# Two edits in the message stage of a graph network: attributes weighted ahead and added by VectorE, gamma and x1 over two groups at a time

## The chip, the cores and the metric

One core of one Trainium2 chip. The metric is the device time of one execution in microseconds, as the median of several runs. Engines are named TensorE (PE; PEld is its weight load), VectorE (DVE), ScalarE (ACT), GpSimd (POOL) and SyncE (SP, whose queue issues most DMAs).

## The reference

50000 nodes with 128 features, 25000 edges sorted by their target, all float32. Two graph layers are computed one after the other, each with a residual and a layer norm:

```python
# layer 0: two rounds of a sum over edges and a two-layer perceptron
agg = segment_sum(x[src], dst); h = relu(relu((x + agg) @ W1 + b1) @ W2 + b2)   # twice
x1 = layernorm(x + h)
# layer 1: gated messages
gate_logits = e[src] @ Ws + bs + (e[dst] @ Wd + bd) + (a @ Wa + ba)
msg = sigmoid(gate_logits) * (e[src] @ Wm + bm)
agg = segment_sum(msg, dst)
upd = silu(concat([e, agg]) @ W1 + b1) @ W2 + b2
out = layernorm(e + (layernorm(e + upd) * gamma + beta))
```

with e = x1 and a the edge attributes (25000 x 128).

## The kernel before

Nodes are worked on in 98 groups of 512 (128 partitions x J = 4 rows), edges in 49 tiles of 512; one tile goes with one pair of groups. There are three stages, A, B and C, each a loop written out once per engine, with semaphores between the engines. Every engine works through its own program in order.

**Stage A** (`gin` with `norm` false) does the first round of layer 0 for one group a step. GpSimd gathers the rows of x at the edges' sources, TensorE sums them with selection matrices (L855), and two layers follow (L864, L875). In every second step TensorE also multiplies one tile of attributes with Wa (L878 to L885): the tile arrives as attT (features on the partitions, 4 x 128 edges), and four products with a piece of attT as the stationary operand give a bank with edges on the partitions. ScalarE copies it to SBUF (L1032), SP stores it as `weighed` (L1273).

**Stage B** is the second round with the first layer norm; it stores x1. The diff touches in it only the buffer xin, eight tensors that become slices of one.

**Stage C** (`step_c` on each engine) is the message layer. A step handles one pair of groups and, three pairs ahead, one tile of edges.

- TensorE (L888 to L965), in this order: transposes of the gathered rows of the tile's sources and targets (L940); the first layer of the pair's first group (L903, and L917, which sums the messages with the selection matrices); transposes of the second group's nodes (L897); the gate's logits in bank 3, which are four transposes of the weighed attributes (L948), Ws (L950) and Wd (L952); the message product Wm (L953); the second layer of the first group (L926, L928); the first layer of the second group; node transposes; the message through W1g (L962); the second layer of the second group (L926, L928), which waits for ScalarE's hidden activation of that group.
- ScalarE (L1045 to L1103): copies of the transposed ends (L1080); the final normalisation of an older group (L1001); the hidden activation (L1055) and node copy (L1059) of the pair's groups; tanh of the logits into `gate` (L1088) and half the message (L1090); then, once the scale chain is done, the normalisation of the last pair (L1073) in eight pieces of 128, six of them ahead of the second group's hidden activation and two behind it; last the copy of the message rows (L1103).
- VectorE (L722 to L772): the second layer's result plus its residual for the last pair's second group (L730) and its statistics (L572, `row_stats`, two operations); selection matrices for the next pair (L565, `build`); gamma (L758) and x1 (L761) for each of the two groups of the pair before the last, in place in y2; statistics of the first of these groups (`second_stats(0)`); `scales.end()`; the message as gate times half message (L768); the index of a later tile (L556); statistics of the other group; the sum and statistics of the present pair's first group.

The layer norm's scale comes from a chain of 13 small operations (`Scales`, L600 to L613, ended by `off`, L607), each of which waits for the one before. The program puts them one at a time between other operations: `scales.go()` issues the next link, `build` calls it between its pieces, and `scales.end()` issues whatever links are left. A pair has seven selection pieces (three and four), so one link ahead of the builds and seven in them are out before gamma begins.

- SP (L1308 to L1350), in order: store of a tile's message rows, loads of message blocks, loads of xin for the pair two ahead (these wait for `y2`), load of weighed attributes into attT four tiles later in the same buffer (waits for `logits`), stores of the output.
- GpSimd gathers the edges' ends, eight gathers a step, once VectorE has written the tile's index.

Of the kernel before, what the change touches and what calls it, by code (L numbers as in the profile page):

```python
# [8 lines left out]
ALU = mybir.AluOpType  # L9
ACT = mybir.ActivationFunctionType  # L10
AX = mybir.AxisListType

N, D, E = 50000, 128, 25000
# [4 lines left out]
P = 128  # L18
J = 4
GROUP = P * J  # L20
GROUPS = -(-N // GROUP)
BODY = 8
ROUNDS = GROUPS // BODY
SLOTS = 4
# [22 lines left out]
UNITS = BODY // 2  # L47
# [91 lines left out]
def gnn_kernel(nc, t, out):  # L139

    ctx = ExitStack()
    with ctx:
        def sb(name, shape, dt=F32):
            return ctx.enter_context(nc.sbuf_tensor(name, shape, dt))
# [4 lines left out]
        def sems(stage, names):  # L149
            return {n: sem(f"{stage}_{n}") for n in names.split()}  # L150
# [13 lines left out]
        o = 0  # L164
# [12 lines left out]
        ident = consts[:, o:o + P]  # L177
# [39 lines left out]
        bias = {n: sb(f"col_{n}", [D, 1]) for n in cols}  # L217
# [17 lines left out]
        b2a = sb("b2a", [P, 1, D])  # L235


        xin = [sb(f"xin{u}", [P, J, D]) for u in range(BODY)]
        xres = [sb(f"xres{u}", [P, J, D]) for u in range(BODY)]
        xsrc = sb("xsrc", [P, 2 * PER_SUPER, D])  # L240
        esrc = [sb(f"esrc{u}", [P, J, D]) for u in range(UNITS)]
# [43 lines left out]
        def by_j(b):  # L285
            return b[:, :].rearrange("p (j q) -> p j q", j=J)
# [5 lines left out]
        def layer_sems(name, names, outs=SLOTS):  # L292
# [4 lines left out]
        A = {**layer_sems("a", GIN + " y"), "x": x, "w1": weights["W1a"], "b1": bias["b1a"], "w2": weights["W2a"], "norm": False, "any": False, "no": 0, "banks": 2, "sels": 2}  # L297
        B = {**layer_sems("b", GIN + " y stats chain normed", outs=BODY), "res": slot_sems("b_res", BODY),
             "x": h1, "w1": weights["W1b"], "b1": bias["b1b"], "w2": weights["W2b"], "b2": brow_bf["b2b"], "norm": True, "any": False, "no": 1, "banks": SLOTS, "sels": 2}
        C = {"name": "c", "outs": SLOTS, **sems("c", "index built edgeT edges logits gatemm half msgT msgmm msg xT xTs sumT aggT w1 hid w2 y "  # L300
                                      "stats chain normed wb y2 stats2 out"),
             "in": slot_sems("c_in", UNITS), "res": slot_sems("c_res", UNITS), "gathered": slot_sems("c_gathered", UNITS), "att": slot_sems("c_att", UNITS),
             "msgs": slot_sems("c_msgs", UNITS), "blocks": slot_sems("c_blocks"), "stored": slot_sems("c_stored"), "x": x1, "any": False, "no": 2, "sels": SLOTS}
# [22 lines left out]
        def upto(r, u):  # L326

            return r * BODY + u + 1
# [26 lines left out]
        def unit_upto(r, u):  # L355
            return r * UNITS + u + 1

        def member(pair, i):
            return (pair[0], 2 * pair[1] + i)
# [92 lines left out]
        def _(dve):  # L452
# [269 lines left out]
            def step_c(C, r, u):  # L722
# [29 lines left out]
                        build(member(after, i), C, scales.go)  # L752
                        scales.go()
                if scaled:
                    for i in range(2):
                        g = member(scaled, i)
                        dve.wait_ge(C["normed"], upto(*g))
                        v.tensor_tensor(y2[:, g[1]], y2[:, g[1]], gamma[:].to_broadcast([P, J, D]), ALU.mult).then_inc(C["wb"], 1)  # L758
                        scales.go()
                        dve.wait_ge(C["wb"], upto(*g))  # L760
                        v.tensor_tensor(y2[:, g[1]], y2[:, g[1]], xin[g[1]][:], ALU.add).then_inc(C["y2"], 1)  # L761
                        scales.go()
                scales.go()
                second_stats(0)
                scales.end()
                if tile and not C["any"]:
# [29 lines left out]
        def _(pe):  # L796
# [49 lines left out]
            def gin(L):  # L846
                def step(r, u):
# [29 lines left out]
                    if group_at(r, u, 0) and (tile := weighed_at(r, u, L)):  # L877
                        s = tile[1]  # L878
                        pe.wait_ge(C["att"][s], 16 * (tile[0] + 1))
                        if not isinstance(r, int) or unit_number(*tile) >= 2:  # L880

                            pe.wait_ge(T["copied"], unit_number(*tile) - 1)
                        for j in range(J):
                            ins = te.matmul(by_j(banks[6 + s % 2])[:, j, :], attT[s][:, j, :], weights["Wa"][:], start=True, stop=True)
                        ins.then_inc(T["product"], 1)  # L885
                run(pe, step, 0, 2)

            def step_c(C, r, u):  # L888
# [54 lines left out]
                    first_layer(member(pair, 0), 0)  # L943
                    nodes(member(pair, 1))
                if tile:
                    pe.wait_ge(C["att"][tile[1]], 16 * (TILES_IN[tile[1]] + tile[0] + 1))
                    for j in range(J):
                        te.matmul(by_j(banks[3])[:, j, :], attT[tile[1]][:, j, :], ident, start=(j == 0), stop=False, is_transpose=True)  # L948
                    pe.wait_ge(C["edges"], unit_number(*tile) * 2 + 1)
                    te.matmul(by_j(banks[3]), weights["Ws"][:], srcT[:], start=False, stop=False)  # L950
                    pe.wait_ge(C["edges"], unit_number(*tile) * 2 + 2)
                    te.matmul(by_j(banks[3]), weights["Wd"][:], dstT[:], start=False, stop=True).then_inc(C["logits"], 1)  # L952
                    te.matmul(by_j(banks[0]), weights["Wm"][:], srcT[:], start=True, stop=True).then_inc(C["gatemm"], 1)  # L953
# [27 lines left out]
        def _(act):  # L981
# [63 lines left out]
            def step_c(C, r, u):  # L1045
# [38 lines left out]
                    nodes(member(pair, 1), 1)  # L1084
                normed_of(1)
                if tile:
                    act.wait_ge(C["logits"], unit_upto(*tile))
                    a.activation(gate[:], by_j(banks[3]), ACT.Tanh, bias=half_gate_bias[:, 0:1], scale=0.5)  # L1088
                    act.wait_ge(C["gatemm"], unit_upto(*tile))
                    a.activation(half_msg[:], by_j(banks[0]), ACT.Identity, bias=half_bm[:, 0:1], scale=0.5).then_inc(C["half"], 1)  # L1090
                first_normed(0, range(J))
# [140 lines left out]
        def _(sp):  # L1232
# [75 lines left out]
            def step_c(C, r, u):  # L1308
# [32 lines left out]
                if ahead and regular:  # L1341
                    q, s = unit_number(*ahead), ahead[1]
                    if not isinstance(r, int) or q >= UNITS:
                        sp.wait_ge(C["logits"], unit_upto(*ahead) - UNITS)
                    sp.dma_start(attT[s][:].rearrange("p j f -> p (j f)"), weighed[bass.ds(q * P, P), :]).then_inc(C["att"][s], 16)
                if old:
                    for i in range(2):
# [63 lines left out]
```

## Time and profile before

| | |
|---|---|
| median of 3 runs | 1401.41 us (1399.76 to 1401.45) |
| the profiled execution | 1398.49 us, span 1396.6 us |
| mean granted TensorE clock | 0.974 |
| busy, share of the span | PE 89%, PEld 71%, DVE 77%, ACT 69%, POOL 66% |
| stages, by the timeline | A from about 50 us, B from about 400 us, C from about 770 us to the end |
| instructions | 31897 |

The span is the time from the first to the last instruction in the profile of one execution; the execution's own time has about 2 us more around it. Busy times of ScalarE, VectorE and TensorE are those of their instructions, which overlap a little where one begins before the one before has ended. A row of a timeline gives the start and duration in us, the engine, the line of the kernel, the operation, its output and inputs, how many instructions are merged into it, and in brackets how long the engine stood idle before it and what it waited for.

### The profile page before, as it was taken

What the parts mean: (1) busy time and instruction counts of PE and PEld (TensorE: products, weight loads), DVE (VectorE), ACT (ScalarE), POOL (GpSimd) and SP (SyncE); (2) the same over time, 40 slices, a digit from 0 to 9 for tenths busy, and PEclk for the clock granted to TensorE, in tenths of its full rate; (3) what the DMA queues carried; (4) which work ended last, traced back from release to release, by engine and by line L of the source; (5) the groups of instructions that cost most, each with busy time, mean ns of one, the idle gap of its engine ahead of it and who ended that gap; (6) DMA issues with size and microseconds to landing.
All of it is one profiled execution on the core that took longest, in us unless ns stands there. A gap on an engine that the chain in (4) does not pass through costs nothing.

```text
span 1396.6 us, 31897 instructions
## 1 busy us (share of the span) xinstructions
PE 1246.8 (89%) x7663; PEld 995.3 (71%) x7663; DVE 1079.6 (77%) x3966; ACT 963.6 (69%) x2060; POOL 928.5 (66%) x958
## 2 busy tenths in 40 slices
PE   0599999999969999999996599999999999999972
PEld 0487777778857787777775377777777777777751
DVE  5466666666638999999999158888888888888876
ACT  0144444444425777777777368999999999999986
POOL 5577777777747777777776777776666666666100
PEclk9999999999979999999998799999999999999995
DMA  5398888889758888888885466666666666666531
GB/s 81 121 324 277 286 276 285 276 284 278 237 180 270 272 274 271 266 275 269 275 273 176 139 199 200 218 213 214 211 210 211 213 208 212 214 208 216 163 121 73
DMA packets 212362, 313.19 MB, mean 224 GB/s; under 512 B 47658, under 2 KB 84336, under 8 KB 212310
## 3 DMA queue, kind: packets, MB, share of 16 engines
q1 hardware_dynamic: 169302, 250.06, 53.3%
q0 software_dynamic: 30400, 62.37, 17.2%
q10 hardware_dynamic: 12608, 0.20, 0.6%
q8 instruction: 16, 0.26, 0.1%
q14 instruction: 36, 0.29, 0.1%
HBM read 210.05 MB, written 102.45 MB: 224 GB/s over the span
## 4 chain that ended last, share of the span: by engine, by line
PE 60%; DMA 11%; issue 9%; DVE 9%; POOL 6%; ACT 3%; DVEq 1%; POOLq 0%; ACTq 0%; SPq 0%
PE bank L855 8%; PE bank L917 6%; PE bank L928 6%; POOL xsrc L1124 6%; PE bank L903 6%; PE bank L864 5%; DMA xsrc<-h,index 5%; DMA xsrc<-in_x,index 5%; PE bank L875 4%; PE bank L940 3%; PE bank L962 3%; PE bank L950 3%; PE bank L952 3%; PE bank L953 3%; PE bank L897 3%
## 5 line engine op out<-in xcount | busy, mean ns | idle before, releaser
L1124 POOL DMA_INDIRECT xsrc<-h,index x270 | 266.5, 987 | 95.3 <-issue 68.6
L1001 ACT ACTIVATE outt<-ysum,off,rstd 128x128 f32<-128x128 f32 x784 | 322.8, 489 | 3.9 <-DVE off L607 3.9
L1124 POOL DMA_INDIRECT xsrc<-in_x,index x270 | 256.9, 951 | 94.2 <-issue 69.8
L565 DVE TENSOR_SCALAR sel<-consts,dst_local 128x188 f32<-128x188 f32 (+6 forms) x1026 | 293.7, 314 | 0.1
L855 PE MATMUL bank<-sel,xsrc 128*128 128x188 f32 (+6 forms) x1368 | 229.2, 307 | 55.4 <-DMA xsrc<-in_x,index 30.2
L1124 POOL DMA_INDIRECT esrc<-x,tile_index x196 | 186.4, 951 | 101.8 <-issue 54.1
L855 PEld LDWEIGHTS bank<-sel,xsrc 128*128 128x128 f32 x1368 | 207.0, 193 | 64.7 <-issue 48.5
L1124 POOL DMA_INDIRECT edst<-x,tile_index x196 | 200.3, 1022 | 64.3 <-issue 58.9
L572 DVE BATCH_NORM_STATS2 stats<-ysum 128x6 f32<-128x256 f32 x588 | 222.3, 420 | 3.4
L1016 ACT ACTIVATE hid<-bank,col_b1a 128x512 f32<-128x512 f32 x98 | 67.4, 687 | 171.0 <-PE bank L864 171.0
L1073 ACT ACTIVATE ysum<-ysum,off,rstd 128x128 f32<-128x128 f32 x392 | 161.5, 483 | 18.9 <-DVE off L607 17.8
L679 DVE TENSOR_TENSOR hT<-bank,xin 128x512 f32<-128x512 f32 x98 | 67.8, 692 | 136.4 <-PE bank L855 136.4
L917 PEld LDWEIGHTS bank<-sel,xsrc 128*128 128x128 f32 x684 | 109.9, 191 | 48.0 <-issue 47.3
L875 PEld LDWEIGHTS bank<-W2a,hid 128*128 128x128 f32 x784 | 102.8, 191 | 46.5 <-issue 46.4
L1016 ACT ACTIVATE hid<-bank,col_b1b 128x512 f32<-128x512 f32 x98 | 67.3, 687 | 95.1 <-PE bank L864 93.6
L875 PEld LDWEIGHTS bank<-W2b,hid 128*128 128x128 f32 x784 | 103.2, 192 | 34.9 <-issue 32.1
L928 PEld LDWEIGHTS bank<-W,hid 128*128 128x128 f32 x784 | 105.1, 195 | 18.5 <-issue 15.2
L730 DVE TENSOR_TENSOR ysum<-bank,xin 128x512 f32<-128x512 f32 x98 | 67.0, 684 | 65.3 <-PE bank L928 65.3
L917 PE MATMUL bank<-sel,xsrc 128*128 128x188 f32 (+5 forms) x684 | 110.7, 301 | 0.0
L928 PE MATMUL bank<-W,hid 128*128 128x128 f32 x784 | 105.2, 278 | 0.0
L864 PE MATMUL bank<-hT,W1a 128*128 128x512 f32 x196 | 103.4, 610 | 0.0
L875 PE MATMUL bank<-W2b,hid 128*128 128x128 f32 x784 | 103.3, 274 | 0.0
(137 smaller groups left out, 2386.8 us busy)
## 6 DMA issues: line engine op xcount, KB each, us to landing
xin<-in_node_tiles SPq DMA_DIRECT2D x98, 256.0 KB, 4.4
xin<-h SPq DMA_DIRECT2D x98, 256.0 KB, 2.9
xres<-in_x SPq DMA_DIRECT2D x98, 256.0 KB, 3.6
xin<-x SPq DMA_DIRECT2D x98, 256.0 KB
h<-outt SPq DMA_DIRECT2D x97, 256.0 KB
x<-outt SPq DMA_DIRECT2D x97, 256.0 KB
out_dram<-outt SPq DMA_DIRECT2D x97, 256.0 KB
xsrc<-msgs SPq DMA_DIRECT2D x270, 64.0 KB
```

What stands on the lines that cost most here:

```text
L565: last = v.tensor_scalar(sel[u % L["sels"]][:, :, r0:r1], local_node[:, :, q0:q0 + r1 - r0], goes_to, None, ALU.is_equal)
L572: last = v.bn_stats(stats[:, t, :], values[:, 2 * t:2 * t + 2, :].rearrange("p e d -> p d e"))
L855: last = te.matmul(acc[:, :, r0:r1], xsrc[:, ring(u, n), :], sel[u % 2][:, :, r0:r1], start=(r0 == 0), stop=(not L["norm"] and r1 == P))
L864: te.matmul(by_j(banks[2 + s]), L["w1"][:], hT[s][:], start=True, stop=True).then_inc(L["mm1"], 1)
L875: last = te.matmul(acc[:, j, :], hid[s][:, j, :], L["w2"][:], start=not L["norm"], stop=(not L["norm"] or j == J - 1))
L903: te.matmul(acc, weights["W1x"][:], hT[i][:], start=True, stop=False)
L917: ins = te.matmul(acc[:, :, r0:r1], xsrc[:, ring(g[1], n), :], sel[g[1] % SLOTS][:, :, r0:r1], start=False, stop=(r1 == P))
L928: ins = te.matmul(acc[:, j, :], hid[i][:, j, :], weights["W2"][:], start=False, stop=(j == J - 1))
L1001: last = a.activation(outt[u % L["outs"]][:, j, :], value[:, j, :], ACT.Identity, bias=ln["off"][:, c:c + 1], scale=ln["rstd"][:, c:c + 1])
L1016: a.activation(hid[s][:], by_j(banks[2 + s]), ACT.Relu, bias=L["b1"][:, 0:1]).then_inc(L["hid"], 1)
L1073: ins = a.activation(y2[:, g[1], j, :], y[:, g[1] % SLOTS, j, :], ACT.Identity, bias=LN[u % 2]["off"][:, c:c + 1], scale=LN[u % 2]["rstd"] ...
L1124: g.indirect_dma_start(dest, None, rows, bass.IndirectOffsetOnAxis(ap=index, axis=0)).then_inc(done, 16)
```

## The change

In stage A the attributes are multiplied with Wa as the stationary operand and the whole tile attT as the moving one, so that the product has features on the partitions. In stage C the four transposes of the weighed attributes go; TensorE's logits hold only the products with Ws and Wd, and VectorE adds the attributes to them (bank 3 plus attT, into `gate`). ScalarE's tanh then reads `gate` in place and waits for the new semaphore `whole`; SP's load of the next attributes into the same buffer waits for it too. Gamma and x1 of a pair's two groups become one operation each over both groups, for which the eight buffers xin become slices of one tensor. The calls of `scales.go()` around them change with them: five before, three after.

```diff
--- before.py
+++ after.py
@@ -235,7 +235,8 @@
         b2a = sb("b2a", [P, 1, D])
 
 
-        xin = [sb(f"xin{u}", [P, J, D]) for u in range(BODY)]
+        xin_all = sb("xin_all", [P, BODY, J, D])
+        xin = [xin_all[:, u] for u in range(BODY)]
         xres = [sb(f"xres{u}", [P, J, D]) for u in range(BODY)]
         xsrc = sb("xsrc", [P, 2 * PER_SUPER, D])
         esrc = [sb(f"esrc{u}", [P, J, D]) for u in range(UNITS)]
@@ -297,7 +298,7 @@
         A = {**layer_sems("a", GIN + " y"), "x": x, "w1": weights["W1a"], "b1": bias["b1a"], "w2": weights["W2a"], "norm": False, "any": False, "no": 0, "banks": 2, "sels": 2}
         B = {**layer_sems("b", GIN + " y stats chain normed", outs=BODY), "res": slot_sems("b_res", BODY),
              "x": h1, "w1": weights["W1b"], "b1": bias["b1b"], "w2": weights["W2b"], "b2": brow_bf["b2b"], "norm": True, "any": False, "no": 1, "banks": SLOTS, "sels": 2}
-        C = {"name": "c", "outs": SLOTS, **sems("c", "index built edgeT edges logits gatemm half msgT msgmm msg xT xTs sumT aggT w1 hid w2 y "
+        C = {"name": "c", "outs": SLOTS, **sems("c", "index built edgeT edges logits whole gatemm half msgT msgmm msg xT xTs sumT aggT w1 hid w2 y "
                                       "stats chain normed wb y2 stats2 out"),
              "in": slot_sems("c_in", UNITS), "res": slot_sems("c_res", UNITS), "gathered": slot_sems("c_gathered", UNITS), "att": slot_sems("c_att", UNITS),
              "msgs": slot_sems("c_msgs", UNITS), "blocks": slot_sems("c_blocks"), "stored": slot_sems("c_stored"), "x": x1, "any": False, "no": 2, "sels": SLOTS}
@@ -752,15 +753,20 @@
                         build(member(after, i), C, scales.go)
                         scales.go()
                 if scaled:
-                    for i in range(2):
-                        g = member(scaled, i)
-                        dve.wait_ge(C["normed"], upto(*g))
-                        v.tensor_tensor(y2[:, g[1]], y2[:, g[1]], gamma[:].to_broadcast([P, J, D]), ALU.mult).then_inc(C["wb"], 1)
-                        scales.go()
-                        dve.wait_ge(C["wb"], upto(*g))
-                        v.tensor_tensor(y2[:, g[1]], y2[:, g[1]], xin[g[1]][:], ALU.add).then_inc(C["y2"], 1)
-                        scales.go()
-                scales.go()
+                    b = member(scaled, 1)
+                    both = slice(b[1] - 1, b[1] + 1)
+                    dve.wait_ge(C["normed"], upto(*b))
+                    v.tensor_tensor(y2[:, both], y2[:, both], gamma.rearrange("p (o j) d -> p o j d", o=1).to_broadcast([P, 2, J, D]), ALU.mult).then_inc(C["wb"], 1)
+                    scales.go()
+                if tile and not C["any"]:
+                    dve.wait_ge(C["att"][tile[1]], 16 * (TILES_IN[tile[1]] + tile[0] + 1))
+                    dve.wait_ge(C["logits"], unit_upto(*tile))
+                    v.tensor_tensor(gate[:], by_j(banks[3]), attT[tile[1]][:], ALU.add).then_inc(C["whole"], 1)
+                    scales.go()
+                if scaled:
+                    dve.wait_ge(C["wb"], unit_upto(*scaled))
+                    v.tensor_tensor(y2[:, both], y2[:, both], xin_all[:, both], ALU.add).then_inc(C["y2"], 2)
+                    scales.go()
                 second_stats(0)
                 scales.end()
                 if tile and not C["any"]:
@@ -880,9 +886,7 @@
                         if not isinstance(r, int) or unit_number(*tile) >= 2:
 
                             pe.wait_ge(T["copied"], unit_number(*tile) - 1)
-                        for j in range(J):
-                            ins = te.matmul(by_j(banks[6 + s % 2])[:, j, :], attT[s][:, j, :], weights["Wa"][:], start=True, stop=True)
-                        ins.then_inc(T["product"], 1)
+                        te.matmul(by_j(banks[6 + s % 2]), weights["Wa"][:], attT[s][:], start=True, stop=True).then_inc(T["product"], 1)
                 run(pe, step, 0, 2)
 
             def step_c(C, r, u):
@@ -943,11 +947,8 @@
                     first_layer(member(pair, 0), 0)
                     nodes(member(pair, 1))
                 if tile:
-                    pe.wait_ge(C["att"][tile[1]], 16 * (TILES_IN[tile[1]] + tile[0] + 1))
-                    for j in range(J):
-                        te.matmul(by_j(banks[3])[:, j, :], attT[tile[1]][:, j, :], ident, start=(j == 0), stop=False, is_transpose=True)
                     pe.wait_ge(C["edges"], unit_number(*tile) * 2 + 1)
-                    te.matmul(by_j(banks[3]), weights["Ws"][:], srcT[:], start=False, stop=False)
+                    te.matmul(by_j(banks[3]), weights["Ws"][:], srcT[:], start=True, stop=False)
                     pe.wait_ge(C["edges"], unit_number(*tile) * 2 + 2)
                     te.matmul(by_j(banks[3]), weights["Wd"][:], dstT[:], start=False, stop=True).then_inc(C["logits"], 1)
                     te.matmul(by_j(banks[0]), weights["Wm"][:], srcT[:], start=True, stop=True).then_inc(C["gatemm"], 1)
@@ -1084,8 +1085,8 @@
                     nodes(member(pair, 1), 1)
                 normed_of(1)
                 if tile:
-                    act.wait_ge(C["logits"], unit_upto(*tile))
-                    a.activation(gate[:], by_j(banks[3]), ACT.Tanh, bias=half_gate_bias[:, 0:1], scale=0.5)
+                    act.wait_ge(C["whole"], unit_upto(*tile))
+                    a.activation(gate[:], gate[:], ACT.Tanh, bias=half_gate_bias[:, 0:1], scale=0.5)
                     act.wait_ge(C["gatemm"], unit_upto(*tile))
                     a.activation(half_msg[:], by_j(banks[0]), ACT.Identity, bias=half_bm[:, 0:1], scale=0.5).then_inc(C["half"], 1)
                 first_normed(0, range(J))
@@ -1341,7 +1342,7 @@
                 if ahead and regular:
                     q, s = unit_number(*ahead), ahead[1]
                     if not isinstance(r, int) or q >= UNITS:
-                        sp.wait_ge(C["logits"], unit_upto(*ahead) - UNITS)
+                        sp.wait_ge(C["whole"], unit_upto(*ahead) - UNITS)
                     sp.dma_start(attT[s][:].rearrange("p j f -> p (j f)"), weighed[bass.ds(q * P, P), :]).then_inc(C["att"][s], 16)
                 if old:
                     for i in range(2):
```

## Rows read from the trace of the kernel before

**Rows 1.** Busy time by stretch: span, PE, PEld, DVE, ACT, POOL, PEclk, DMA share, GB/s

```profile
150.00:250.00 100.00, 94.81 (x613) 79.65 (x612) 62.21 (x190) 43.69 (x73) 75.78 (x80) 1.00 0.88 281
1100.00:1200.00 100.00, 99.97 (x609) 77.40 (x608) 87.89 (x304) 95.74 (x215) 67.55 (x69) 1.00 0.68 216
```

**Rows 2.** Chain that ended last, 1000 to 1060 us: shares, and one piece

```profile
by line: PE bank L917 16.0%; PE bank L928 15.4%; PE bank L903 15.1%; PE bank L940 9.7%; PE bank L962 7.4%; PE bank L897 7.4%; PE bank L950 7.2%; PE bank L952 7.2%; PE bank L953 7.2%; PE bank L926 3.9%; PE bank L948 3.6%; issue 0.0%
...
1003.72 0.44 PE bank L948 x4
```

**Rows 3.** Waits, 900 to 1250 us: us in total, times, longest

```profile
DVE ysum L730 <- PE bank L928: 33.9, 30, 1.3
```

**Rows 4.** Timeline of VectorE in stage C: first and last step, and its gamma

```profile
826.18 0.69 DVE L730 TENSOR_TENSOR ysum<-bank,xin 128x512 f32<-128x512 f32 x1 [2.42 <-PE bank L928]
...
1337.48 0.69 DVE L730 TENSOR_TENSOR ysum<-bank,xin 128x512 f32<-128x512 f32 x1 [1.43 <-PE bank L928]
...
1341.11 0.68 DVE L758 TENSOR_TENSOR ysum<-ysum,gamma 128x512 f32<-128x512 f32 x1
```

**Rows 5.** Timeline of one step of stage C, all engines

```profile
1012.07 0.69 DVE L730 TENSOR_TENSOR ysum<-bank,xin 128x512 f32<-128x512 f32 x1 [1.17 <-PE bank L928]
...
1016.02 0.68 DVE L758 TENSOR_TENSOR ysum<-ysum,gamma 128x512 f32<-128x512 f32 x1
...
1016.27 1.02 PE L952 MATMUL bank<-dstT,Wd 128*128 128x512 f32 x2
...
1016.62 0.16 DVE L613 SCALAR_TENSOR_TENSOR rstd<-rest,rstd 128x16 f32<-128x16 f32 x1
...
1016.73 0.69 DVE L761 TENSOR_TENSOR ysum<-ysum,xin 128x512 f32<-128x512 f32 x1
...
1017.34 0.17 DVE L609 TENSOR_TENSOR rest<-rstd 128x16 f32<-128x16 f32 x1
...
1018.75 0.17 DVE L613 SCALAR_TENSOR_TENSOR rstd<-rest,rstd 128x16 f32<-128x16 f32 x1
...
1018.96 0.17 DVE L607 SCALAR_TENSOR_TENSOR off<-stats,rstd 128x16 f32<-128x16 f32 x1
...
1019.05 0.76 DVE L572 BATCH_NORM_STATS2 stats<-ysum 128x6 f32<-128x256 f32 x2
...
1019.17 2.42 ACT L1073 ACTIVATE ysum<-ysum,off,rstd 128x128 f32<-128x128 f32 x6 [0.29 <-DVE off L607]
...
1019.72 0.68 DVE L768 SCALAR_TENSOR_TENSOR msgT<-gate,half_msg 128x512 f32<-128x512 f32 x1
...
1021.49 0.67 ACT L1055 ACTIVATE hid<-bank,b_x 128x512 f32<-128x512 f32 x1
...
1023.65 0.69 DVE L730 TENSOR_TENSOR ysum<-bank,xin 128x512 f32<-128x512 f32 x1 [1.11 <-PE bank L928]
```

**Rows 6.** Timeline where a step of stage C ends, all engines

```profile
1045.02 0.66 ACT L1055 ACTIVATE hid<-bank,b_x 128x512 f32<-128x512 f32 x1
...
1045.73 0.39 PE L926 MATMUL bank<-brow_all,ones_bf 65*128 65x512 bf16 x1
...
1047.06 0.69 DVE L730 TENSOR_TENSOR ysum<-bank,xin 128x512 f32<-128x512 f32 x1 [1.00 <-PE bank L928]
```

**Rows 7.** Groups of VectorE by form, 900 to 1250 us: busy us, mean ns

```profile
L758 DVE TENSOR_TENSOR ysum<-ysum,gamma 128x512 f32<-128x512 f32 x61 | 41.7, 683 | 0.0
...
L609 DVE TENSOR_TENSOR rest<-rstd 128x16 f32<-128x16 f32 x90 | 15.1, 168 | 0.0
```

**Rows 8.** Groups by line, stage A, 100 to 350 us

```profile
L884 PE MATMUL bank<-Wa,attT 128*128 128x128 f32 x296 | 39.1, 275 | 0.0
```

**Rows 9.** Waits of TensorE, stage A, 100 to 350 us

```profile
PE bank L855 <- DMA xsrc<-in_x,index: 13.6, 18, 1.3
```

**Rows 10.** Timeline of TensorE near the end of stage C

```profile
1347.31 0.61 PE L926 MATMUL bank<-brow_all,ones_bf 65*128 65x512 bf16 x1 [3.71 <-ACT hid L1055]
1347.71 1.92 PE L928 MATMUL bank<-W,hid 128*128 128x128 f32 x8
```

## The prediction

> **What bounds the kernel now.** The diff touches one step of the first stage and, in the third stage, the step of a pair of groups, so I first asked for busy time by stretches [rows 1]. In 150 to 250 us (first stage) TensorE is busy 94.81 of 100 us; in 1100 to 1200 us (third stage) it is 99.97, with ScalarE at 95.74 and VectorE at 87.89. So the third stage looks like TensorE's, but two other engines are close behind, and busy shares don't say whether they are tied to it in a ring.
>
> The chain that ended last, over 60 us of the third stage, holds nothing but TensorE lines [rows 2]; the four transposes of the attributes (L948) are one piece of 0.44 us. The waits of the same stage show the other side: VectorE idles at the start of its step until TensorE's second layer (L928) is done, 33.9 us in 30 steps [rows 3], 1.13 us each. That is the slack of VectorE's part, if nothing else depends on it.
>
> Then the length of a step. L730 with an idle time in front of it is the first operation of VectorE's step (the sum of the last pair's second group). It comes at 826.18 and, 44 steps later, at 1337.48 [rows 4]: 511.30/44 = 11.62 us a step. The row that the whole argument needs is one step in order of time [rows 5], the one from 1012.07 to 1023.65, because it shows a **ring**: VectorE's sum (1012.07) leads to the statistics, the builds of the selections, gamma and x1 and between them the links of the scale chain, up to off (L607), which ends at 1019.13. ScalarE, which has idled 0.29 us for it, starts the first six normalisations (L1073) 0.04 us later. Behind them in its program stands the hidden activation of the second group (L1055, 2.32 us after their start). TensorE's second layer waits for that, and VectorE's next step waits for the second layer. How fast the ring can close is seen where TensorE itself waited for the activation [rows 6]: it ended at 1045.02 + 0.66 = 1045.68, TensorE began L926 at 1045.73, and VectorE's next step began at 1047.06, 1.38 us after the activation.
>
> So the ring of the step shown is 7.06 (from 1012.07 to the end of off) + 0.04 + 2.32 + 0.67 + 1.38 = 11.47 us, against 11.62 us a step. Two bounds lie 0.15 us apart, and the change shortens one and lengthens the other.
>
> **The change, part by part.**
>
> *Removed from TensorE:* the four transposes, 0.44 us a step [rows 2]. Its own work falls to 11.62 - 0.44 = 11.18 us.
>
> *Two operations for four.* A 128x512 operation of VectorE lets the next start after 0.60 us (L758 to the link behind it, 1016.02 to 1016.62), and the one after that link starts 0.11 us later [rows 5]. No operation of 1024 elements is in the trace. The slope from L609 (16 elements, 168 ns) to L758 (512, 683 ns) is 515/496 = 1.04 ns an element [rows 7], so 512 more cost 0.53 us: 1.13 us to the next start, 1.22 us to the end. The other bound is two narrow ones, 2 x 0.69 = 1.38 us to the end. I take the slope, since both rows are of the same kind of operation.
>
> *Added:* logits plus attributes, 128x512 with one side from PSUM. L730 is that form, and the price is that of L761, 0.61 us to the next start. It waits for the logits: L952 ends at 1017.29 in the step shown, 5.22 us into it, 0.44 us earlier without the transposes, so at 4.78. VectorE gets there at 3.95 + 1.13 + 0.11 = 5.19 us. No wait, with 0.4 us to spare.
>
> *Moved without being named so:* the links. One link is issued after each operation; the old order had 12 issued by the second x1 and the thirteenth, off, just behind it, ahead of the statistics (L572 starts at 1019.05, after off). The new order has only three places for links 9 to 11 (behind gamma, behind the new add, behind x1). The first statistics of the scaled pair then come, and only after them the last two links. The statistics now also wait for the wide x1 just issued.
>
> From the start of gamma to the end of off, new: 1.13 + 0.11 (gamma, link) + 0.61 + 0.11 (the add, link) + 1.22 + 0.04 (x1 to its end, and from a result to the operation that waits for it, as from 1018.75 + 0.17 to 1018.96) + 0.67 (statistics, 1019.05 to 1019.72) + 0.21 + 0.17 (link, off) = 4.27 us. Old: 1016.02 to 1019.13 = 3.11 us. So off comes **1.16 us later**, at 8.22 us, and the ring becomes 3.95 + 4.27 + 0.04 + 2.32 + 0.67 + 1.38 = **12.63 us**. TensorE, with 11.18 us of work, then waits some 1.4 us a step ahead of its second layer, and its saving is worth nothing.
>
> *ScalarE* can start the gate (L1088) after the new add, at 5.19 + 0.69 + 0.04 = 5.92 us, where before it could from 5.22. At 0.67 us each, as L1055 of the same size, it is done with it and with the half message by 7.3 us: 0.9 us earlier than off, so it idles and this wait costs nothing by itself. The order behind it is unchanged, so the normalisations and the hidden activation just follow off.
>
> *The queues.* On SP the attribute load now waits for the new add (5.8 us), but ahead of it in the queue stand the two node loads that wait for x1 (now 7.13 us for both), so the new wait is over when it is reached. The first node load starts some 1.8 us later than before; what it brings is transposed near the end of the next step. POOL gets its indices about 1.16 us later in a step that is 1.0 us longer; it is busy 67.55 of 100 us [rows 1]. Both cost nothing, and without this cover a late load would stop TensorE at the transposes of L897 and L940.
>
> *First stage:* per pair eight passes of L884 (296 rows for 37 tiles, 275 ns each) become two passes of 512 columns [rows 8]. The eight take 39.1/37 = 1.06 us, two passes of 128x512 take 1.02 us (as L952 in rows 5): at most 0.04 x 49 = 2 us, at least nothing, where gathers and not TensorE set the pace. I take -1.0.
>
> *Ends of the third stage:* in the two steps before the scaling begins TensorE stays the bound: -0.9. In the seven last steps without a tile the statistics stand ahead of off (+0.67) and two wide operations replace four narrow ones (-4 x 0.71 + 2 x 1.24 = -0.36): +0.31 each, and a link or two more: +2.5.
>
> Here the Trainium skill, "Perfetto Trace Analysis", section "Optimizing Scalar/DVE Operations", has a rule with two sides: grouping small operations helps a saturated engine, and an engine that is not saturated but causes bubbles on others is better served by splitting them. VectorE at 87.89 of 100 is the second kind. By the first side the step would gain 0.36 us, by the second it loses.
>
> **Sum.** 44 x (12.63 - 11.62) = +44.4; -0.9; +2.5; -1.0: +45.0 us. The profiled execution has a span of 1396.6 and a time of 1398.49 us, so 1443.5 us; the median of the three runs, 1401.41, stands 2.9 us above that execution, so **1446 us** for a median.
>
> **Rivals.**
> 1. *TensorE remains the bound and the rest hides.* For it: TensorE is all of the chain [rows 2], and VectorE idles 1.13 us a step [rows 3]. Then 46 steps gain 0.44 = 20.2, and the first stage 1.0: 1380 us. Against it: ScalarE already waits for off in the step shown, and the ring has 0.15 us to give, not 1.16. [...] Chance 0.08.
> 2. *It cancels:* the ring grows by no more than 0.2 us, because the wide operations are cheaper than the slope, or the ring closes faster than the one place that shows it. Then loss and gain meet within 0.2% (2.8 us, what a measurement of this kernel can tell from no change): 1401 us. Chance 0.04.
> 3. *Slower, and the clock falls too.* TensorE's new waits, 1.4 us a step, come 44 times in a row. In the first stage 18 waits of at most 1.3 us [rows 9] left the granted clock at 1.00 [rows 1]. After the wait of 3.71 us L926 and L928 took from 1347.31 to 1347.71 + 1.92, 2.32 us [rows 10], where they, with VectorE's start behind them, took 1045.73 to 1047.06 = 1.33 us [rows 6]: the lower of the clock's two levels (1.2 instead of 2.4 GHz). If it fell in every step, 44 x 0.99 = +44 us come on top: 1490 us. The rows show the high level beside waits of up to 1.3 us and the low one behind a wait of 3.71; 1.4 lies near the first. It decides if the granted clock of the third stage falls at all. Chance 0.06.
> 4. *The merging saves nothing:* the wide operations cost two narrow ones. Then 2 x 0.16 x 44 = +14 us on the forecast; that is inside its range.
>
> **How the numbers follow.** The forecast's case has 0.82. Its upper end is rival 4, 1460 us. Its lower end comes from the builds: without gathers beside them gamma starts 1341.11 - 1337.48 = 3.63 us into the step [rows 4] instead of 3.95; if the longer step moves the gathers off the builds, 44 x 0.32 = -14: 1432 us. I add 2 us on both sides for the ends and the first stage: 1430 to 1462. That leaves out the rivals 1 to 3, 0.18. Faster 0.08, same 0.04, slower 0.82 + 0.06 = 0.88.
>
> **What would show it.** Right: a step of about 12.6 us in the third stage; off starting after the statistics and some 8.05 us into VectorE's step; ScalarE idle about 1 us a step ahead of L1073; TensorE's L926 waiting for the hidden activation in nearly every step; a wide operation near 1.22 us; the new add without a wait. Wrong: TensorE still without gaps and a step near 11.2 us (rival 1), or half-clock matmuls in the middle of the stage (rival 3). The forecast fails most easily at the order of off against the statistics, which carries more than half of the 1.16 us.

## The result and the profile after

The changed kernel takes **1445.38 us** (median of 4 runs, 1444.21 to 1448.75) against 1401.43 us of the kernel before: a ratio of 1.0321, 95% interval 1.0305 to 1.0337. It is slower by 44 us; the forecast was 1446 us.

Busy time of the changed kernel by stretch (columns as in [rows 1]):

```profile
150.00:250.00 100.00, 95.18 (x520) 71.34 (x519) 61.97 (x189) 43.15 (x72) 75.76 (x80) 0.98 0.88 277
...
1100.00:1200.00 100.00, 91.67 (x529) 68.06 (x528) 84.64 (x281) 90.13 (x201) 68.92 (x65) 1.00 0.63 196
```

In the first stage the busy shares are much as they were. In the third, all three engines that do arithmetic are less busy than before: TensorE 91.67 for 99.97, VectorE 84.64 for 87.89, ScalarE 90.13 for 95.74. When none of the three is busier and the stage is longer, the place to look is where they wait for one another. The waits of the changed kernel, 900 to 1250 us (total us, times, longest):

```profile
DVE ysum L731 <- PE bank L932: 46.6, 28, 1.7
...
PE bank L930 <- ACT hid L1056: 29.8, 28, 1.3
ACT ysum L1074 <- DVE off L608: 28.0, 28, 1.0
...
PEld bank L944 <- ACT msgrow L1104: 6.6, 28, 0.2
...
ACT gate L1089 <- DVE gate L764: 0.8, 3, 0.4
```

Read as a circle: VectorE waits for the second layer (1.66 us a step), TensorE for the hidden activation (1.06), ScalarE for off (1.00), and off is VectorE's. Each of the three waits comes in each of the 28 steps. The new wait that the diff names, ScalarE's gate on the new add, comes to 0.8 us in all, in three of the steps.

One step of the changed kernel in order of time, all engines, to be laid beside [rows 5] and [rows 6]:

```profile
1020.87 0.69 DVE L731 TENSOR_TENSOR ysum<-bank,xin_all 128x512 f32<-128x512 f32 x1 [1.67 <-PE bank L932]
...
1024.67 1.22 DVE L759 TENSOR_TENSOR ysum<-ysum,gamma 128x1024 f32<-128x1024 f32 x1
...
1024.96 1.02 PE L953 MATMUL bank<-dstT,Wd 128*128 128x512 f32 x2
...
1026.02 0.69 DVE L764 TENSOR_TENSOR gate<-bank,attT 128x512 f32<-128x512 f32 x1
...
1026.71 1.22 DVE L768 TENSOR_TENSOR ysum<-ysum,xin_all 128x1024 f32<-128x1024 f32 x1
1026.74 0.72 ACT L1089 ACTIVATE gate<-gate,half_gate_bias 128x512 f32<-128x512 f32 x1
...
1027.96 0.76 DVE L573 BATCH_NORM_STATS2 stats<-ysum 128x6 f32<-128x256 f32 x2
...
1028.83 0.17 DVE L608 SCALAR_TENSOR_TENSOR off<-stats,rstd 128x16 f32<-128x16 f32 x1
...
1029.04 2.42 ACT L1074 ACTIVATE ysum<-ysum,off,rstd 128x128 f32<-128x128 f32 x6 [1.00 <-DVE off L608]
...
1031.37 0.67 ACT L1056 ACTIVATE hid<-bank,b_x 128x512 f32<-128x512 f32 x1
...
1032.09 0.39 PE L930 MATMUL bank<-brow_all,ones_bf 65*128 65x512 bf16 x1 [1.06 <-ACT hid L1056]
...
1033.41 0.69 DVE L731 TENSOR_TENSOR ysum<-bank,xin_all 128x512 f32<-128x512 f32 x1 [1.66 <-PE bank L932]
```

Off now stands behind the statistics (L573) and ends at 1029.00, 8.13 us into the step (7.97 to 8.49 in the 28 steps), where it ended 7.06 us into the step of [rows 5]. From there on the rows are the old ones: 0.04 to the normalisation, 2.33 to the hidden activation, 0.67 for it, 1.37 to VectorE's next step.

First and last such step of VectorE (compare [rows 4]):

```profile
832.28 0.69 DVE L731 TENSOR_TENSOR ysum<-bank,xin_all 128x512 f32<-128x512 f32 x1 [2.06 <-PE bank L932]
...
1384.35 0.69 DVE L731 TENSOR_TENSOR ysum<-bank,xin_all 128x512 f32<-128x512 f32 x1 [1.73 <-PE bank L932]
```

44 steps lie between them: (1384.35 - 832.28)/44 = 12.55 us a step against 11.62.

The new and widened operations, groups by form, 900 to 1250 us:

```profile
L768 DVE TENSOR_TENSOR ysum<-ysum,xin_all 128x1024 f32<-128x1024 f32 x28 | 34.1, 1219 | 0.0
L759 DVE TENSOR_TENSOR ysum<-ysum,gamma 128x1024 f32<-128x1024 f32 x28 | 34.1, 1218 | 0.0
L764 DVE TENSOR_TENSOR gate<-bank,attT 128x512 f32<-128x512 f32 x28 | 19.3, 689 | 0.9
```

### The profile page after: what moved, and what is told of

The parts are those of the page before. It is cut to its first block, busy times and chain, and to the rows that moved or that the text cites. A ratio compares the mean times of both kernels' runs of the same rounds, so it can differ in the third digit from the quotient of the medians.

```text
span 1446.9 us, 30952 instructions
## 1 busy us (share of the span) xinstructions
PE 1244.9 (86%) x7173; PEld 949.7 (66%) x7173; DVE 1098.3 (76%) x3917; ACT 969.2 (67%) x2060; POOL 962.1 (66%) x958
## 4 chain that ended last, share of the span: by engine, by line
PE 35%; DVE 21%; issue 16%; DMA 11%; ACT 11%; POOL 6%; DVEq 1%; ACTq 0%; POOLq 0%; SPq 0%
PE bank L861 8%; ACT ysum L1074 6%; POOL xsrc L1125 5%; PE bank L870 5%; DMA xsrc<-h,index 5%; PE bank L881 5%; DMA xsrc<-in_x,index 5%; DVE stats L573 4%; PE bank L932 3%; DVE ysum L768 3%; DVE sel L566 3%; ACT hid L1056 2%; PE bank L944 2%; PE bank L865 2%; DVE ysum L731 2%
## 5 line engine op out<-in xcount | busy, mean ns | idle before, releaser
L566 DVE TENSOR_SCALAR sel<-consts,dst_local 128x188 f32<-128x188 f32 (+6 forms) x1026 | 288.8, 310 | 0.0
L1125 POOL DMA_INDIRECT edst<-x,tile_index x196 | 228.3, 1165 | 63.9 <-issue 59.2
L1125 POOL DMA_INDIRECT esrc<-x,tile_index x196 | 190.6, 972 | 108.4 <-DVE tile_index L557 55.2
L573 DVE BATCH_NORM_STATS2 stats<-ysum 128x6 f32<-128x256 f32 x588 | 222.6, 420 | 3.4
L680 DVE TENSOR_TENSOR hT<-bank,xin_all 128x512 f32<-128x512 f32 x98 | 67.8, 692 | 138.8 <-PE bank L861 138.8
L731 DVE TENSOR_TENSOR ysum<-bank,xin_all 128x512 f32<-128x512 f32 x98 | 67.0, 684 | 87.4 <-PE bank L932 87.4
L881 PE MATMUL bank<-W2a,hid 128*128 128x128 f32 x784 | 105.1, 278 | 0.0
```

Source lines behind the costliest of these rows:

```text
L566: last = v.tensor_scalar(sel[u % L["sels"]][:, :, r0:r1], local_node[:, :, q0:q0 + r1 - r0], goes_to, None, ALU.is_equal)
L573: last = v.bn_stats(stats[:, t, :], values[:, 2 * t:2 * t + 2, :].rearrange("p e d -> p d e"))
L731: v.tensor_tensor(y[:, s], by_j(banks[6]), xin[g[1]][:], ALU.add).then_inc(C["y"], 1)
L881: last = te.matmul(acc[:, j, :], hid[s][:, j, :], L["w2"][:], start=not L["norm"], stop=(not L["norm"] or j == J - 1))
L1125: g.indirect_dma_start(dest, None, rows, bass.IndirectOffsetOnAxis(ap=index, axis=0)).then_inc(done, 16)
```

## The experiments

In all of them stage C's step is the distance of VectorE's first operation from its first full step to the one 44 steps later, divided by 44. Every ratio is to the kernel before, run on the same chip beside it. The edits are shown shortened: words in brackets and "..." stand for code that is left out.

| run | median us | ratio, 95% interval | first and last step, us | step, us |
|---|---|---|---|---|
| off_first | 1416.66 | 1.0115, 1.0098 to 1.0132 | 827.03, 1353.90 | 11.97 |
| only_merge | 1421.56 | 1.0152, 1.0135 to 1.0169 | 825.93, 1356.58 | 12.06 |
| only_att | 1411.87 | 1.0075, 1.0058 to 1.0092 | 829.68, 1352.41 | 11.88 |
| off_late | 1432.81 | 1.0213, 1.0194 to 1.0232 | 831.65, 1372.27 | 12.29 |
| wa_first | 1401.26 | 0.9997, 0.9984 to 1.0010 | | |
| x1_behind | 1405.29 | 1.0027, 1.0018 to 1.0037 | 831.75, 1349.96 | 11.78 |
| before_behind | 1392.60 | 0.9926, 0.9906 to 0.9947 | 829.74, 1336.99 | 11.53 |
| sum_ahead | 1390.59 | 0.9919, 0.9902 to 0.9935 | 829.66, 1335.19 | 11.49 |
| norm_behind | 1399.28 | 0.9994, 0.9984 to 1.0003 | 826.96, 1342.00 | 11.71 |
| norm_behind_b | 1416.69 | 1.0121, 1.0106 to 1.0137 | 826.81, 1360.68 | 12.13 |

### Order, merging and the add, one at a time

**off_first** changes the place of two links and nothing else:

```diff
-                second_stats(0)
                 scales.end()
+                second_stats(0)
```

> The changed kernel with the last links of the scale chain issued ahead of the statistics of the scaled pair instead of behind them; every operation stays. Theory (a ring through VectorE's chain, ScalarE's normalisation, the hidden activation and TensorE's second layer sets the step): from gamma's start to the end of off it falls from 4.31 to about 3.6 us, the step from 12.55 to about 11.85 us, so 1445 - 44 x 0.70 = 1415 us, and TensorE still waits for the hidden activation. Rival (the added operation itself, or its load on VectorE, is the cost, and order is nothing): 1445 us as before.

Measured 1416.66 us. One step of it on VectorE, from the sum to the next one:

```profile
1330.00 0.69 DVE L731 TENSOR_TENSOR ysum<-bank,xin_all 128x512 f32<-128x512 f32 x1 [1.08 <-PE bank L932]
...
1333.63 1.22 DVE L759 TENSOR_TENSOR ysum<-ysum,gamma 128x1024 f32<-128x1024 f32 x1
...
1337.30 0.17 DVE L608 SCALAR_TENSOR_TENSOR off<-stats,rstd 128x16 f32<-128x16 f32 x1
1337.39 0.76 DVE L573 BATCH_NORM_STATS2 stats<-ysum 128x6 f32<-128x256 f32 x2
...
1341.87 0.69 DVE L731 TENSOR_TENSOR ysum<-bank,xin_all 128x512 f32<-128x512 f32 x1 [1.08 <-PE bank L932]
```

Off starts ahead of the statistics and ends 1337.47 - 1330.00 = 7.47 us into the step (7.40 to 7.67 in the steps from 900 us on). 1445.38 - 1416.66 = 29 us of the 44 come back with the same operations, so what those operations cost VectorE is not the whole cause. The other 15 us stay because off still ends later than the 7.06 us of [rows 5], with the new add ahead of it.

**off_late** makes the same point from the other side, in the kernel before: all operations stay narrow and unmerged; only three of the five places for links go, so that the last three links fall behind the statistics.

```diff
                         v.tensor_tensor(y2[:, g[1]], ... gamma ...
-                        scales.go()
                         dve.wait_ge(C["wb"], upto(*g))
                         v.tensor_tensor(y2[:, g[1]], ... xin[g[1]][:] ...
                         scales.go()
-                scales.go()
                 second_stats(0)
```

> The kernel before with every operation, size and buffer as it was; only three of the five places for links around gamma and x1 are taken away, so that three links stand behind the statistics, as in the changed kernel. Ring theory: gamma to the end of off about 4.1 us instead of 3.11, the ring 3.93 + 4.1 + 4.41 = 12.45 us against 11.62 of TensorE: 1401 + 44 x 0.83 = 1438 us. Rival (what VectorE has to do counts, not the order): 1401 us.

Measured 1432.81 us, 12.29 us a step. Three small links behind the statistics instead of ahead of them cost 32 us, with no operation added anywhere. The rival that counts VectorE's work is out.

**only_merge** takes the two wide operations into the kernel before, with a link behind each:

```diff
+                    both = slice(b[1] - 1, b[1] + 1)
+                    v.tensor_tensor(y2[:, both], y2[:, both], gamma..., ALU.mult)
+                    scales.go()
+                    v.tensor_tensor(y2[:, both], y2[:, both], xin_all[:, both], ALU.add)
+                    scales.go()
```

> The kernel before with only gamma and x1 merged over two groups (two places for links instead of five); the attributes as before. Theory: TensorE's work stays 11.62 us a step, but three links now stand behind the statistics: gamma to the end of off about 3.76 us instead of 3.11, the ring 3.93 + 3.76 + 4.41 = 12.1 us, so 1401 + 44 x 0.48 = 1422 us. Rival (the added operation is the cost, merging only saves VectorE time): 1401 us or a little less.

Measured 1421.56 us, and in its waits ScalarE waits for off and TensorE for the activation, with no attribute touched. Merging does save: off_late has the same three links behind the statistics and is 1432.81 - 1421.56 = 11 us slower. But it takes away the gaps in which the links ran.

**only_att** keeps four narrow operations and puts the add between the groups, with five places for links:

```diff
+                for i in range(2):
+                    (gamma, go, x1, go for group i)
+                    if i == 0: gate = bank 3 + attT; scales.go()
                 scales.go()
                 second_stats(0)
```

> The changed kernel with gamma and x1 as four narrow operations again, the new add between the two groups, five places for links so that off is issued ahead of the statistics. Theory: gamma to the end of off about 3.6 us, the ring 3.84 + 3.61 + 4.40 = 11.85 us against 11.18 of TensorE: 1445 - 44 x 0.70 = 1415 us, slower than the kernel before although TensorE does less. Rival (only the merging and its order hurt): TensorE's saving shows, about 1382 us.

Measured 1411.87 us: slower than before although TensorE has four transposes less a step. The add by itself, in the ring, costs more than TensorE's 0.44 us are worth.

**wa_first** changes only the product of the first stage.

```diff
-                        for j in range(J):
-                            ins = te.matmul(by_j(banks[6 + s % 2])[:, j, :], attT[s][:, j, :], weights["Wa"][:], ...)
+                        te.matmul(by_j(banks[6 + s % 2]), weights["Wa"][:], attT[s][:], ...)
```

> The kernel before with only the product of the first stage changed to Wa as the stationary operand; the third stage still transposes it, so its logits take the attributes' product transposed and the output is not the reference's. The forecast's term for this part: -2 to 0 us, so 1399 to 1401 us. Rival (the first tiles of the third stage began 1 to 5 us later in the profiles of the kernels with this product than in those without): the product costs 1 to 5 us, 1402 to 1406 us.

Ratio 0.9997, 0.9984 to 1.0010, that is -2.2 to +1.4 us: the forecast's term can't be told from nothing, and all but the lowest part of the rival's 1 to 5 us is excluded. A later start of stage C doesn't come from the product alone: before_behind and only_merge both have the old product, and their steps start at 829.74 and at 825.93.

### Off out of the ring

**x1_behind** is the changed kernel with off ahead of x1, and x1 and the statistics behind the message.

```diff
                 gate = bank 3 + attT
+                scales.end()
                 x1 over both groups
-                second_stats(0)
-                scales.end()
                 msgT
+                second_stats(0)
                 second_stats(1)
```

> The changed kernel with x1 and both statistics of the scaled pair moved behind off and behind the message operation; every operation stays. Theory: off ends some 6.5 us into VectorE's step, the ring closes in about 10.9 us and no longer binds; TensorE's work (11.18 us) and ScalarE's (about 11.15 us) do: a step of 11.2 to 11.4 us, 1445 - 44 x 1.25 = 1390 us (1384 to 1398), faster than the kernel before. Rival (the added operation or the features-first product costs time by itself): above 1415 us.

Measured 1405.29 us: neither the theory's 1384 to 1398 nor the rival's 1415 and more. The waits of this run show what came next:

```profile
DVE ysum L731 <- PE bank L931: 19.7, 30, 0.7
PE bank L929 <- DVE ysum L731: 18.1, 30, 0.9
```

TensorE's second layer of the second group writes bank 6, which VectorE's sum of the first group (L731 at the end of its step) must have read before. Putting everything behind off made that sum late: a second ring, through another operation of the same engine. **sum_ahead** moves that sum in front of the statistics:

```diff
                 msgT
+                if pair:
+                    first_sum(member(pair, 0), other["stats"][:, 0, 0])
                 second_stats(0)
                 second_stats(1)
-                if pair:
-                    first_sum(member(pair, 0), other["stats"][:, 0, 0])
```

> The changed kernel with off ahead of x1, then x1, the message, the sum of the pair's first group, and the statistics of the scaled pair last. In the run with x1 behind off TensorE's second layer waited for that sum to free bank 6 (18.1 us in 30 steps). Theory: with the sum ahead of the statistics that wait goes, and ScalarE is next: the normalisation starts some 7.0 us into the step, 7.0 + 2.32 + 0.67 + 1.38 = 11.35 us a step against 11.62 before, so about 1389 to 1393 us, faster than the kernel before. Rival (VectorE, busy 92 of 100 us there, is the bound itself): a step of 11.6 to 11.8 us, 1401 to 1408 us.

Measured 1390.59 us, and the wait for the sum is gone from the list. This version has every operation of the changed kernel and is faster than both kernels, than the kernel before by 0.8%. The time lies in the range that was expected, but the step is 11.49 us and not the 11.35 of its sum.

**before_behind** does the same in the kernel before, whose TensorE work is untouched (off right behind the builds; gamma and x1, message, sum, statistics after it).

> The kernel before with off issued right behind the builds, then the four gamma and x1 operations, the message, the sum of the pair's first group, and the statistics last; TensorE's work stays. Ring theory: the ring closes in about 9.4 us, far below TensorE's 11.62 us, so nothing is gained: 1401 us, within 4 us. Rival (VectorE's chain also set the pace of the kernel before): clearly faster, 1390 us or less.

Measured 1392.60 us: outside what the theory said, though not as far as its rival. Busy time by stretch of this run, and then of sum_ahead:

```profile
1000.00:1200.00 200.00, 200.00 (x1224) 156.13 (x1223) 186.09 (x622) 191.70 (x433) 137.70 (x139) 1.00 0.69 215
```

```profile
1000.00:1200.00 200.00, 198.28 (x1150) 147.80 (x1149) 189.30 (x609) 194.29 (x435) 143.43 (x140) 1.00 0.68 216
```

With the ring out of the way TensorE is at 200.00 of 200 and a step takes 11.53 us, so the old mean of 11.62 held some 0.09 us of waiting. Two rows of the waits of the kernel before, 900 to 1250 us, that are gone here, add up to it:

```profile
PEld bank L940 <- ACT msgrow L1103: 2.0, 9, 0.2
...
PEld bank L926 <- ACT hid L1055: 0.7, 3, 0.3
```

That is 2.7 us in 30 steps. The copy of the message rows stands behind the hidden activation and the normalisations in ScalarE's program, and TensorE's transposes of the next tile reuse its bank. So a late off reaches TensorE by two ways, and in the kernel before more often by the message rows than by the activation that the ring was followed through.

In the profiled executions the shorter step is worth 511.30 - 507.25 = 4 us in the 44 steps. The rest is at the end of the stage, in steps without a tile: from the last of the 44 steps to the end of the span 1396.6 - 1337.48 = 59.1 us before, 1391.3 - 1336.99 = 54.3 us here. TensorE's waits for the activation there reach 3.71 us before [rows 10] and 1.01 us here, so the trace puts this gain down to the ring as well; no run shows it by itself.

Between sum_ahead and before_behind stands what the attributes' new way and the merging together are worth in this order: 2 us, with intervals that overlap. TensorE's 0.44 us are gone from its work there, yet the step fell by 0.04 us only. ScalarE is busy 194.29 of 200, and TensorE waits for it again: for the message rows in each of 30 steps (6.8 us in all, 900 to 1250 us), for the hidden activation in 19 (6.4 us).

**norm_behind** tried to relieve ScalarE in sum_ahead: the hidden activation first, four normalisations behind it and four behind the message rows. **norm_behind_b** is the same move in before_behind.

```diff
-                first_normed(0, range(J))
-                first_normed(1, range(2))
                 hidden(member(pair, 1), 1); nodes(member(after, 0), 0)
-                first_normed(1, range(2, J))
+                first_normed(0, range(J))
                 a.copy(msgrow ...)
+                first_normed(1, range(J))
```

> The run with the sum ahead of the statistics, and on ScalarE the normalisations of the last pair moved behind the second group's hidden activation (four behind it, four behind the message rows). In that run TensorE was busy 99.1 and ScalarE 97.3 of 100 us and a step took 11.50 us, though TensorE's own work is about 11.1. Theory: ScalarE's order holds it there (the hidden activation stands behind six normalisations that start 7.1 us into the step); with the activation ahead of them the step falls to 11.15 to 11.35 us, 1390.6 - 44 x 0.25 = 1380 us (1374 to 1386). Rival (ScalarE has too much to do, 11.1 us of work, and VectorE 10.9, so the order only moves its idle time): 1387 to 1395 us.

> The same move on ScalarE in the kernel before with gamma and x1 behind off, where TensorE was busy 100.0 of 100 us and its step took 11.53 us. Theory: TensorE's own work is the bound there, so the move gives nothing: 1392 us, within 4 us. Rival (the move helps whatever bounds, by the end of the stage for example): 1385 us or less.

Both missed, theory and rival: 1399.28 and 1416.69 us, both slower than where they came from. The waits of norm_behind:

```profile
ACT hid L1055 <- PE bank L920: 20.8, 30, 0.7
PEld bank L943 <- ACT msgrow L1101: 18.8, 30, 0.6
...
DVE msgT L772 <- ACT half_msg L1090: 14.0, 30, 0.7
```

The activation now waits for TensorE's first layer, with nothing put in the gap, and the message rows come so late that TensorE waits at the next tile's transposes, which reuse their bank. That is how the trace reads; no run took one of these waits away, so what each costs stays open.

## Why the prediction was right, and where it was not

- **The ring.** Forecast 12.63 us a step, measured 12.55; the effect 44 x (12.55 - 11.62) = 41 us against 44.4. Its pieces: off 8.13 us into the step shown (8.22 forecast), 0.04, 2.33, 0.67 and 1.37 us (0.04, 2.32, 0.67, 1.38). That the ring sets the step is shown by off_first and off_late, which move it by order alone.
- **The statistics ahead of off** were called the larger part of the delay. off_first bears it out: moving only these two links gives 12.55 - 11.97 = 0.58 us a step back.
- **The wide operation:** 1.22 us by the slope, 1.219 and 1.218 measured. The bound of two narrow ones (rival 4) is out.
- **The new add without a wait, 0.4 us to spare:** this step failed. In the step shown the logits end at 1024.96 + 1.02 = 1025.98 and the add starts at 1026.02, 5.15 us into the step: it waits for them. In 11 of the 28 steps from 900 to 1250 us it starts within 0.04 us of the logits' end, as here. In the step shown gamma starts after 3.80 us, not 3.95, and the logits come at 5.11 us, not 4.78. About half of that delay, 0.17 us, is TensorE's wait for the message rows at the head of its step (L944), which the forecast left out; 0.13 us are the sums of this step's messages, in eight pieces where the step of the forecast had six. The two errors nearly cancel, which was luck. They also speak against the forecast's lower end, quicker builds: in the last four of the 44 steps, without gathers beside the builds, gamma starts 3.63 to 3.77 us into the step, yet the add still starts at 5.07 to 5.22 us, and the steps take 12.46 and 12.61 us.
- **TensorE's saving worth nothing:** so it was, by the waits; no run has the new add with the transposes kept. TensorE waits 29.8/28 = 1.06 us a step for the activation, against 1.4 forecast, and 6.6/28 = 0.24 us for the message rows. The Trainium skill's "Perfetto Trace Analysis", section "Identifying the Most-Contended Engine", says to optimize the engine with the highest occupancy first, and to judge TensorE's headroom by the useful work that it does and the busy share of its weight loads. In [rows 1] the weight loads were busy 77.40 of 100 us and ScalarE 95.74; by matmul time TensorE stood first, at 99.97. This case does not test the advice by itself, as the same change that relieved TensorE also lengthened the ring.
- **First stage:** -1.0 forecast, half of its bound of 2 us; wa_first can't tell it from nothing (-2.2 to +1.4 us).
- **The sum against the profiled execution.** That execution took 1448.75 us, 50.3 above the one of before: 41 in the 44 steps, 832.28 - 826.18 = 6 ahead of them, and (1446.9 - 1384.35) - 59.1 = 3.4 behind them. The 6 us were not in the sum. The profiles of the other kernels start these steps anywhere between 825.93 and 831.75, and the profiled execution is the slowest of its four, with a mean granted clock of 0.968 against 0.972 to 0.975 in the others; so the spread of executions is the likely reason. That the median came to 0.6 us of the forecast is luck: a ring that was forecast 3.4 us too long met other terms that were too small.
- **Rival 1** (TensorE remains the bound) fell with the result: TensorE was busy 91.67 of 100 us and the step grew. only_att shows the same with the four operations unmerged. **Rival 2** fell with the step of 12.55 us. **Rival 3** (clock): waits of at most 1.3 us a step left the granted clock of the stage at 1.00.
- **TensorE's own work** was taken as 11.62 us. before_behind shows 11.53: the kernel before was itself held up now and then by what stands behind off on ScalarE. That changed no sign here, but it is about half of why the run that took the ring out gained 9 us where the theory said none.

## What to carry to other kernels

When several engines are nearly always busy (here 99.97, 95.74 and 87.89 of 100 us), look for the ring that they form before counting work: start at an operation that waits, follow each wait to the next engine until it comes back, and add up the pieces; its length against the step says which edits can pay. Look for every way back, not only the first one found: here the message rows and the sum of the first group each closed a second one. Small dependent operations that are threaded through the gaps of others need those gaps: merging the big operations takes gaps away and can push the last link behind work that is needed later, so issue what another engine waits for first and let the rest follow. The Trainium skill's "Perfetto Trace Analysis", section "Optimizing Scalar/DVE Operations", says that grouping can improve throughput where the engine is saturated. Here grouping alone (only_merge) cost 20 us on an engine busy 87.89 of 100 us, and off_late shows that the links' order was the cost, since with the operations ungrouped the same order costs 32.

## What the runs showed of the hardware that was not expected

The gate's tanh takes a little longer where it reads its operand from SBUF, in place: 723 ns in the changed kernel (L1089), 677 ns where it read the bank (L1088), in the groups by line between 900 and 1250 us, first of the changed kernel and then of the kernel before:

```profile
L1089 ACT ACTIVATE gate<-gate,half_gate_bias 128x512 f32<-128x512 f32 x28 | 20.2, 723 | 2.7 <-DVE gate L764 0.8
```

```profile
L761 DVE TENSOR_TENSOR ysum<-ysum,xin 128x512 f32<-128x512 f32 x61 | 42.2, 692 | 0.0
...
L1088 ACT ACTIVATE gate<-bank,half_gate_bias 128x512 f32<-128x512 f32 x30 | 20.3, 677 | 0.0
```

No run separates reading from SBUF from writing in place. The next operation of ScalarE, half the message, reads its bank in both kernels and took 668 ns after and 687 ns before, so the slowing is the tanh's own.

On VectorE one operand in PSUM (a bank) instead of SBUF made no difference: 689 ns for the new add (L764), 692 ns for an add between two SBUF tensors of the same size (L761, in the rows of the kernel before above).
